# Rotary attention on one core: the sine product first with a semaphore of its own, and the second block's rotation ahead of the block transposes

## The chip, the cores and the metric

The kernel runs on one core of a Trainium2 chip. The metric is the device time of one execution in microseconds (us); lower is better. A core has five engines with queues of their own: TensorE (PE in the profile; PEld is its weight load), VectorE (DVE), ScalarE (ACT), GpSimd (POOL) and SyncE (SP), which here only issues transfers. Each engine takes its instructions strictly in the order in which they were written, and they meet at semaphores.

## The reference, cut to what matters

The program is a tower of two layers on 16 sequences ("batches") of 256 tokens with 256 features. Only its second part is touched, a causal attention with rotary positions, 16 heads of 16 features:

```
q = (x @ wq_w + wq_b).reshape(b, l, NH, HD)
k = (x @ wk_w + wk_b).reshape(b, l, NH, HD)
...
first, second = jnp.split(inputs, 2, axis=-1)
out = jnp.concatenate([first * cos - second * sin, second * cos + first * sin], axis=-1)
...
scores = jnp.einsum('bnqh,bnkh->bnqk', q, k) / scale
scores = jnp.where(causal, scores, jnp.finfo(scores.dtype).min)
attn = jax.nn.softmax(scores, axis=-1)
ctx = jnp.einsum('bnqk,bnkh->bnqh', attn, v)
```

The input of that part is the layer-normalised residual stream, and its output is added to the stream.

## The kernel before, in words

Everything is float32. `rotary_attention` (L1291) is one of three phases, with a barrier of all engines between them. It works batch by batch; a batch has 256 tokens, that is two blocks of 128 (t = 0, 1), and four steps (g = 0 to 3) of four heads each, numbered through as s = 4b + g. Batches 0, 1, 14 and 15 are written out, batches 2 to 13 are a loop over pairs. There is no scheduler: each engine's order is written by hand in its own `batch` function, and the work of batch b + 1 is prepared inside batch b.

The way of the rotated queries and keys of batch b + 1, all inside batch b:

- PE `qk_proj(b + 1, t)` (L1453) multiplies block t with the joint weights of queries and keys into a PSUM bank called QK0 or QK1. Three PSUM banks (`ring`) serve all such uses in a fixed seating (`SEATING`, L1260); `full` says that a bank is written, `free` that it has been read. QK0 sits in bank 0, in front of REC; QK1 sits in bank 1, in front of Y3.
- DVE `rotate(b + 1, t)` (L1634) reads the bank twice: `t1` = bank x cosines (L1638), `t2` = bank x sines (L1639); the second frees the bank. It stands in step 1 for t = 0 and in step 2 for t = 1.
- POOL `rope(b + 1, t)` (L1393) waits for the bank's `free`, adds the turned halves of `t2` to the bias table `rb` in two instructions (L1397, L1399), and then adds `t1` into `qpad` (L1402), which raises `qk_ready`. The two blocks follow one another on POOL.
- PE `slots(b + 1, 0)` and `slots(b + 1, 1)` (L1472, L1478) transpose `qpad` once both blocks are ready, and DVE `slots` (L1643) copies the two banks, KQ0 and KQ1, to `qkT`. PE `scores(b + 1, 0)` (L1482, L1489 and L1493) can start when KQ0 is copied and `pv(b, 0)`, which stands before it, is issued.

What else is on DVE: `masked` (L1651; L1657 and L1659) adds the causal mask to four heads' scores and takes the row extremes, 16 instructions per step, and waits for the scores; `late_blocks` (L1663, L1668) transposes 32x32 blocks of the exponentials for a way through DRAM (SP L1361 and L1365, `pT1`), which PE `pv` of the same step uses in the next batch; `survey_end` (L1698) finishes the statistics of batch b - 2 with two small aggregations (L1703) and a copy of the means, two elements for each partition, from one SBUF tensor to another (L1707); `weigh` (L1676, L1679) scales the context. ACT computes the exponentials (L1801, L1803) and copies transposed ones to SBUF (L1814).

Of the kernel before, what the change touches and what calls it, by code (L numbers as in the profile page):

```python
# [11 lines left out]
ALU = mybir.AluOpType  # L12
# [6 lines left out]
NT = T // P  # L19
# [8 lines left out]
def need(eng, sem, value):  # L28

    if isinstance(value, int) and value <= 0:  # L30
        return
    eng.wait_ge(sem, value)
# [1250 lines left out]
def seat(name, turn):  # L1283

    if isinstance(turn, int):
        return SEATS[name, turn]
    bank, n = SEATS[name, 2]
    return bank, turn * PER_TURN[bank] + (n - 2 * PER_TURN[bank])


def rotary_attention(nc, sem, a, H, k, kr):  # L1291

    with ExitStack() as ctx:
        sb = lambda name, shape, dt: ctx.enter_context(nc.sbuf_tensor("r_" + name, shape, dt))
        ps = lambda name, shape, dt: ctx.enter_context(nc.psum_tensor("r_" + name, shape, dt))
        s_ = lambda name: sem("r_" + name)
# [10 lines left out]
        t1 = sb("t1", [P, NT, 2 * D], F32)  # L1307
# [26 lines left out]
        rx_ready, cx_ready, biased = (s_(n) for n in ("rx_ready", "cx_ready", "biased"))  # L1334
        e_ready, e_chain, surveyed, s_seam, s_rstd, s_chain = (s_(n) for n in ("e_ready", "e_chain", "surveyed", "s_seam", "s_rstd", "s_chain"))
        z_turned, z_parted, z_moved = (s_(n) for n in ("z_turned", "z_parted", "z_moved"))
        p_passed, d_passed = s_("p_passed"), s_("d_passed")

        halves = lambda v: v.rearrange("p (h f d) -> p h f d", f=2, d=HALF)
        slot = lambda j, i: slice(32 * i - 16 * (j % 2) + 272 * j, 32 * i - 16 * (j % 2) + 272 * j + SLOT)  # L1340
# [12 lines left out]
        with nc.Block() as block:  # L1353
# [14 lines left out]
            @block.gpsimd  # L1368
            def _(pool):
                def inverse_deviation(b):  # L1370
                    need(pool, var, b)
                    carried(pool, p_passed)
                    pool.tensor_scalar(rs[:, :], mv[:, :, 1], EPS, None, ALU.add).then_inc(seam, 1)
                    pool.wait_ge(seam, b)
                    pool.tensor_tensor(rs[:, :], rs[:, :], mhalf[:, 0:NT], ALU.pow).then_inc(rstd, 1)

                def surveyed_deviation(b):

                    need(pool, surveyed, b + 1)
                    carried(pool, p_passed)  # L1380
                    pool.tensor_scalar(srs[:, :], smv[:, :, 1], EPS, None, ALU.add).then_inc(s_seam, 1)
                    need(pool, s_seam, b + 1)
                    carried(pool, p_passed)
                    pool.tensor_tensor(k["rs"][:, bass.ts(b, NT)], srs[:, :], mhalf[:, 0:NT], ALU.pow).then_inc(s_rstd, 1)

                def bias_rows(b):
                    need(pool, xn_ready, b)
                    for t in range(NT):
                        m = pool.tensor_tensor(H[:, bass.ds(b * NT + t, 1), :], H[:, bass.ds(b * NT + t, 1), :],
                                               bo[:, :], ALU.add)  # L1390
                    m.then_inc(biased, 1)

                def rope(b, t):  # L1393

                    bank, n = seat("QK%d" % t, b - 1)
                    need(pool, free[bank], n)
                    pool.tensor_tensor(halves(turned[:, t, :])[:, :, 0, :], halves(t2[:, t, :])[:, :, 1, :],  # L1397
                                       halves(rb[:, t, :])[:, :, 0, :], ALU.add)
                    pool.tensor_tensor(halves(turned[:, t, :])[:, :, 1, :], halves(t2[:, t, :])[:, :, 0, :],  # L1399
                                       halves(rb[:, t, :])[:, :, 1, :], ALU.add).then_inc(turn_chain, 1)  # L1400
                    pool.wait_ge(turn_chain, b * NT + t + 1)
                    pool.tensor_tensor(qpad[:, t, :, :, :, 0:AD].rearrange("p j g h d -> p (j g h) d"),  # L1402
                                       t1[:, t, :].rearrange("p (h d) -> p h d", d=AD),
                                       turned[:, t, :].rearrange("p (h d) -> p h d", d=AD), ALU.add
                                       ).then_inc(qk_ready, 1)

                def expand(b):

                    need(pool, inv_ready, b + 1)
                    carried(pool, p_passed)  # L1410
                    pool.tensor_copy(rx[:, :, :], spread_out(inv[:, :])
                                     ).then_inc(rx_ready, 1)

                def batch(b, odd, first, final):
                    if not first:
                        expand(b - 1)
                    if not final:
                        inverse_deviation(b + 1)
                        bias_rows(b + 1)
                        rope(b + 1, 0)  # L1420
                        rope(b + 1, 1)
                    if not (isinstance(b, int) and b < 2):
                        surveyed_deviation(b - 2)

                pool.memset(qpad[:, :, :, :, :, :], 0.0)
                pool.memset(vpad[:, :, :, :], 0.0).then_inc(consts, 1)
                pool.wait_ge(consts, 1)
                bias_rows(0)
                rope(0, 0)
                rope(0, 1)  # L1430
                batches(pool, batch)
                expand(B - 1)
                surveyed_deviation(B - 2)
                surveyed_deviation(B - 1)
# [175 lines left out]
            def _(dve):  # L1610
# [23 lines left out]
                def rotate(b, t):  # L1634

                    ps_in, done = emptied("QK%d" % t, b - 1)
                    need(dve, qk_ready, NT * (b - 1) + t + 1)
                    dve.tensor_tensor(t1[:, t, :], ps_in[:, :], cosT[:, t, :], ALU.mult)  # L1638
                    dve.tensor_tensor(t2[:, t, :], ps_in[:, :], sinT[:, t, :], ALU.mult).then_inc(done, 1)  # L1639

                def slots(b, g, turn):
                    ps_in, done = emptied("KQ%d" % g, turn)
# [8 lines left out]
                def masked(s, par, pair):  # L1651

                    need(dve, exp_done, 2 * (s - 2) + pair + 1)
                    need(dve, s_done, 2 * (s + 1))
                    carried(dve, d_passed)
                    for h in (2 * pair, 2 * pair + 1):
                        dve.tensor_tensor_reduce(sm[:, par, h, 0:T], psS[:, h, 0:T], mask1[:, :], -1.0, HIGHEST, ALU.add,  # L1657
                                                 ALU.min, nmx[:, par, h, 1:2])
                        m = dve.tensor_tensor_reduce(sm[:, par, h, T:T + P], psS[:, h, T:T + P], mask0[:, :], -1.0, HIGHEST,  # L1659
                                                     ALU.add, ALU.min, nmx[:, par, h, 0:1])  # L1660
                    m.then_inc(nmx_ready, 1)

                def late_blocks(s, par):  # L1663

                    need(dve, exp_done, 2 * (s + 1))
                    carried(dve, d_passed)
                    need(dve, z_parted, 16 * QB * (s - 1))
                    dve.transpose(zst[:, par, :, :].rearrange("p j (h a) -> p h j a", a=32),  # L1668
                                  pr[:, par, :, P:T].rearrange("p h (j b) -> p h j b", b=32)).then_inc(z_turned, 1)
# [50 lines left out]
                def batch(b, odd, first, final):  # L1720
                    s, late_start = b * AS, isinstance(b, int) and b < 2
                    masked(s, 0, 0)
                    if not first:
                        inverse_sums(b - 1)
                    masked(s, 0, 1)
                    if not first:
                        late_blocks(s - 1, 1)
                    if not final:
                        stats(b + 1)
                    slots(b, 2, b)  # L1730
                    if not final:
                        normalise(b + 1)
                    if not late_start:
                        residual(b - 2, b)
                    values(b, odd)

                    masked(s + 1, 1, 0)
                    masked(s + 1, 1, 1)
                    late_blocks(s, 0)
                    slots(b, 3, b)  # L1740
                    if not late_start:
                        survey(b - 2, b)
                    if not final:
                        rotate(b + 1, 0)

                    masked(s + 2, 0, 0)
                    masked(s + 2, 0, 1)
                    late_blocks(s + 1, 1)
                    if not late_start:
                        survey_end(b - 2)  # L1750
                    if not final:
                        rotate(b + 1, 1)
                    if first:
                        gates_and_decays()

                    masked(s + 3, 1, 0)
                    masked(s + 3, 1, 1)
                    if not final:
                        late_blocks(s + 2, 0)
                    if not first:  # L1760
                        weigh(b - 1, b)
                    if not final:
                        slots(b + 1, 0, b)
                        slots(b + 1, 1, b)
# [1153 lines left out]
```

## Time and profile before

| what | value |
|---|---|
| median of 3 runs | 1851.2 us (1849.43 to 1851.23) |
| the profiled execution: its time, and the span of its instructions | 1851.22 us, 1849.3 us |
| TensorE busy, share of the span | 1667.5 us, 90% |
| VectorE busy | 1402.6 us, 76% |
| ScalarE busy | 1120.9 us, 61% |
| GpSimd busy | 568.4 us, 31% |
| mean granted TensorE clock | 0.964 |
| rotary attention, first projection to last copy of means | about 1001 to 1429 us |

1.9 us of the execution lie around the span. In the views below, a timeline row gives the start, the duration, engine, line, operation, output<-input with shapes, how many instructions are merged, and in brackets how long the engine had been idle before it and what released it. Durations of one instruction and the distance to the next start differ a little, as an engine starts an instruction while the one before drains. [...]

### The profile page before, as it was taken

To read this page: it belongs to the slowest core of one execution; us is meant where nothing else is said; L and a number is where in the kernel's file an instruction comes from. 1 tells how busy PE (TensorE), PEld (TensorE's weight loads), DVE (VectorE), ACT (ScalarE), POOL (GpSimd) and SP (SyncE) were. 2 spreads that over 40 slices of the span, in tenths; PEclk is the share of its full clock that TensorE was granted. 3 is DMA by queue.
4 is the path that set the end of the run, shared out by engine and by line. 5 is a ranking of instruction groups with operands and counts; after the bars stand their busy time and mean duration, and the time that the engine had idled before them with its cause. 6 is when DMAs were issued, how large, how long until landed. Compare 5 with 4: busy or idle time off the path is not lost. (4 is left out here: it accounts for less than half of the span.)

```text
span 1849.3 us, 35537 instructions
## 1 busy us (share of the span) xinstructions
PE 1667.5 (90%) x10410; PEld 1205.1 (65%) x10410; DVE 1402.6 (76%) x4516; ACT 1120.9 (61%) x3170; POOL 568.4 (31%) x866
## 2 busy tenths in 40 slices
PE   5799999999999999999997889888886767998887
PEld 4577777777777777666665556666554335887444
DVE  4588888888888888453323888888995889898786
ACT  2355555555555555322221877777785877786897
POOL 4522332233222221300002333333340413443454
PEclk9799999999999999999998999999997889999998
DMA  4977666666666666320000233322331000000011
GB/s 149 199 232 202 196 196 193 193 197 197 197 189 193 197 194 187 123 78 1 1 0 1 75 87 82 84 84 80 86 90 43 1 1 1 1 1 1 18 35 41
DMA packets 153163, 190.67 MB, mean 103 GB/s; under 512 B 18129, under 2 KB 126161, under 8 KB 152785
## 3 DMA queue, kind: packets, MB, share of 16 engines
q1 hardware_dynamic: 151504, 185.12, 33.8%
q0 software_dynamic: 1536, 4.20, 1.6%
q8 instruction: 43, 0.70, 0.2%
q14 instruction: 80, 0.65, 0.1%
HBM read 103.79 MB, written 85.46 MB: 102 GB/s over the span
## 5 line engine op out<-in xcount | busy, mean ns | idle before, releaser
L573 ACT ACTIVATE t_pr<-t_sm,t_nmx 128x256 f32<-128x256 f32 x512 | 253.3, 496 | 85.3 <-DVE t_nmx L418 85.3
L418 DVE CUSTOM_DVE_ANT_0 t_sm<-t_ring,t_mask 128x256 f32<-128x256 f32 x512 | 181.7, 420 | 122.4 <-PE t_ring L318 96.3
L296 PE MATMUL t_ring<-t_xT,t_wqk 128*128 128x256 f32 x1024 | 234.0, 382 | 0.8 <-ACT t_xT L590 0.8
L296 PEld LDWEIGHTS t_ring<-t_xT,t_wqk 128*128 128x128 f32 x1024 | 196.6, 192 | 27.5 <-ACT t_xT L590 1.1
L436 DVE TENSOR_SCALAR t_pr<-t_pr,t_rsu 128x256 f32<-128x256 f32 x512 | 159.5, 383 | 0.0
L582 ACT ACTIVATE t_at<-t_ring,t_bv 128x256 f32<-128x256 f32 x128 | 53.6, 470 | 164.3 <-PE t_ring L351 164.3
L1008 ACT ACTIVATE m_hid<-m_psH,m_bias 128x512 f32<-128x512 f32 x64 | 44.0, 687 | 175.5 <-PE m_psH L929 175.5
L448 DVE STREAM_TRANSPOSE t_st<-t_pr 128x1024 f32<-128x1024 f32 x124 | 146.5, 1218 | 0.0
L1801 ACT ACTIVATE r_pr<-r_sm,r_nmx 128x256 f32<-128x256 f32 x256 | 127.8, 499 | 26.4 <-DVE r_nmx L1659 24.9
L351 PE MATMUL t_ring<-t_pT,t_vs 128*64 128x256 f32 x1024 | 126.9, 390 | 12.0 <-DMA t_pT<-t_blocks 9.9
L318 PE MATMUL t_ring<-t_qk 64*128 64x256 f32 x1024 | 132.6, 400 | 4.3 <-DVE t_qk L426 2.3
L306 PE MATMUL t_ring<-t_wv,t_xT 128*128 128x256 f32 x512 | 126.6, 390 | 0.0
L1657 DVE CUSTOM_DVE_ANT_0 r_sm<-r_psS,kr_mask 128x256 f32<-128x256 f32 x256 | 106.1, 415 | 25.7 <-PE r_psS L1493 22.0
L929 PE MATMUL m_psH<-m_xT,m_w 128*128 128x512 f32 x256 | 121.3, 597 | 3.4 <-ACT m_xT L1000 3.4
L362 PE MATMUL t_psO<-t_wo,t_at 128*128 128x256 f32 x512 | 121.6, 381 | 0.9 <-ACT t_at L582 0.9
L318 PEld LDWEIGHTS t_ring<-t_qk 64*128 64x128 f32 x1024 | 97.1, 193 | 38.9 <-issue 27.0
L939 PE MATMUL m_psO<-m_w,m_hid 128*128 128x256 f32 x512 | 121.3, 380 | 0.0
L939 PEld LDWEIGHTS m_psO<-m_w,m_hid 128*128 128x128 f32 x512 | 96.3, 190 | 37.6 <-issue 23.4
L1814 ACT ACTIVATE r_pT<-r_ring 128x512 f32<-128x512 f32 x128 | 71.7, 595 | 68.5 <-PE r_ring L1503 68.3
L646 POOL TENSOR_SCALAR t_rs<-t_mv 128x2 f32<-128x2 f32 x32 | 8.9, 277 | 339.2 <-DVE t_mv L489 231.7
L306 PEld LDWEIGHTS t_ring<-t_wv,t_xT 128*128 128x128 f32 x512 | 95.4, 196 | 24.1 <-issue 16.5
L351 PEld LDWEIGHTS t_ring<-t_pT,t_vs 128*64 128x64 f32 x1024 | 68.3, 138 | 62.0 <-issue 24.1
(316 smaller groups left out, 3916.8 us busy)
## 6 DMA issues: line engine op xcount, KB each, us to landing
t_blocks<-t_st SPq DMA_DIRECT2D x496, 128.0 KB, 2.3
t_pT<-t_blocks SPq DMA_DIRECT2D x124, 512.0 KB, 4.2
r_late<-r_zst SPq DMA_DIRECT2D x248, 64.0 KB, 1.8
r_pT<-r_late SPq DMA_DIRECT2D x62, 256.0 KB, 2.6
out_dram<-b_res SPq DMA_DIRECT2D x16, 256.0 KB, 2.1
t_tokb<-in_tok_x_dram SPq DMA_DIRECT2D x16, 128.0 KB, 4.5
m_w<-in_mlp_W_dram SPq DMA_DIRECT2D x2, 1024.0 KB, 8.7
m_braw<-in_ter_w_dram SPq DMA_DIRECT2D x2, 1024.0 KB, 12.0
```

The lines of the kernel that those rows point to most:

```text
L296: m = pe.matmul(out[:, i * T:(i + 1) * T], wqk[:, u, j, k, i * P:(i + 1) * P], xT[:, k, :], start=(k == 0), stop=(k == KB - 1))
L306: m = pe.matmul(out[:, t * 2 * P:(t + 1) * 2 * P], xT[:, k, :].rearrange("p (m t) -> p t m", t=NT)[:, t], wv[:, u, k, :], start=(k == 0), ...
L318: m = pe.matmul(outs[h][0][:, t * T:(t + 1) * T], qk[h * DH:(h + 1) * DH, i, 0, t * P:(t + 1) * P], qk[h * DH:(h + 1) * DH, i, 1, :], star ...
L351: m = pe.matmul(out[h * DH:(h + 1) * DH, i * T:(i + 1) * T], vs[:, u, k, c:c + DH], pT[:, u % 2, i, :, k, h * DH:(h + 1) * DH].rearrange(" ...
L362: m = pe.matmul(psO[:, t * D:(t + 1) * D], at[:, i, t * P:(t + 1) * P], wo[:, 2 * u + i, :], start=(u == 0 and i == 0 and t == 0), stop=(u ...
L418: m = dve.tensor_tensor_reduce(sm[:, i, j, :], ps_in[:, t * T:(t + 1) * T], mask[:, par, t, :], -1.0, UNSET, ALU.add, ALU.min, nmx[:, i, j ...
L436: m = dve.tensor_scalar(pr[:, par, i, j, :], pr[:, par, i, j, :], rsu[:, i, j:j + 1], None, ALU.mult)
L448: dve.transpose(st[:, par, i, :, :, :].rearrange("p j k (h a) -> p h j k a", a=32), pr[:, par, i, :, :].rearrange("p h (j b k) -> p (h j) ...
L573: m = nc.scalar.activation(pr[:, par, i, j, :], sm[:, i, j, :], ACT.Exp, bias=nmx[:, i, j:j + 1], scale=-1.0, accum_out=su[:, par, i, j:j ...
L929: m = pe.matmul(psH[:, j % 2, :], w1[:, kb, j * P:(j + 1) * P], xT[:, kb, :], start=(kb == 0), stop=(kb == KB - 1))
L939: m = pe.matmul(psO[:, t, :], hid[:, j % 2, t * P:(t + 1) * P], w2[:, j, :], start=(j == 0 and t % 2 == 0), stop=(j == FB - 1), skip_group ...
L1801: nc.scalar.activation(pr[:, par, h, 0:T], sm[:, par, h, 0:T], ACT.Exp, bias=nmx[:, par, h, 1:2], scale=-1.0, accum_out=su[:, 1, blk, h, f ...
```

## The change

Three edits, all inside `rotary_attention`; no instruction is added to or removed from the arithmetic.

1. DVE `rotate` issues the sine product first; it raises a new semaphore `sines`. The cosine product is second and frees the bank.
2. POOL `rope` waits for `sines` before its two adds, and for the bank's `free` only before the third instruction.
3. DVE issues `rotate(b + 1, 1)` right after the `masked` calls of step 2, ahead of `late_blocks(s + 1, 1)` and `survey_end(b - 2)`.

```
 def rope(b, t):
-    bank, n = seat("QK%d" % t, b - 1)
-    need(pool, free[bank], n)
+    need(pool, sines, b * NT + t + 1)
     pool.tensor_tensor(halves(turned...)...)
     pool.tensor_tensor(halves(turned...)...).then_inc(turn_chain, 1)
+    bank, n = seat("QK%d" % t, b - 1)
+    need(pool, free[bank], n)
     pool.wait_ge(turn_chain, b * NT + t + 1)
...
 def rotate(b, t):
-    dve.tensor_tensor(t1[:, t, :], ps_in[:, :], cosT[:, t, :], ALU.mult)
-    dve.tensor_tensor(t2[:, t, :], ps_in[:, :], sinT[:, t, :], ALU.mult).then_inc(done, 1)
+    dve.tensor_tensor(t2[:, t, :], ps_in[:, :], sinT[:, t, :], ALU.mult).then_inc(sines, 1)
+    dve.tensor_tensor(t1[:, t, :], ps_in[:, :], cosT[:, t, :], ALU.mult).then_inc(done, 1)
...
     masked(s + 2, 0, 0)
     masked(s + 2, 0, 1)
+    if not final:
+        rotate(b + 1, 1)
     late_blocks(s + 1, 1)
     if not late_start:
         survey_end(b - 2)
-    if not final:
-        rotate(b + 1, 1)
```

From here on lines of the changed kernel stand one lower than in the kernel before after the edit in `rope`.

The first place is VectorE's queue in step 2 of a loop batch, between the last `masked` of this step and the first of the next. Before (REGISTER_ALU and ISA rows of L32 are waits and register work):

```order
L1668 STREAM_TRANSPOSE r_zst<-r_pr 128x4x4x32
L1703 BN_AGGR r_smv<-r_st2 128x2 x2
L1707 REGISTER_ALU
L1707 COPY k_mean<-r_smv 128x2
L32 REGISTER_ALU x2
L1638 TENSOR_TENSOR r_t1<-r_ring1,kr_cosT 128x512
L1639 TENSOR_TENSOR r_t2<-r_ring1,kr_sinT 128x512
```

And in the changed kernel:

```order
L1639 TENSOR_TENSOR r_t2<-r_ring1,kr_sinT 128x512
L1640 TENSOR_TENSOR r_t1<-r_ring1,kr_cosT 128x512
L32 REGISTER_ALU
L1669 STREAM_TRANSPOSE r_zst<-r_pr 128x4x4x32
L1704 BN_AGGR r_smv<-r_st2 128x2 x2
L1708 REGISTER_ALU
L1708 COPY k_mean<-r_smv 128x2
```

The two products changed places with each other and went ahead of the transpose, the aggregations and the copy of the means.

The second place is GpSimd's queue in a loop batch, the `rope` of the second block and what follows it. Before:

```order
L32 ISA
L1397 TENSOR_TENSOR r_turned<-r_t2,kr_rb 128x32x8
L1399 TENSOR_TENSOR r_turned<-r_t2,kr_rb 128x32x8
L1401 REGISTER_ALU
L1402 TENSOR_TENSOR r_qpad<-r_t1,r_turned 128x32x16
L1381 TENSOR_SCALAR r_srs<-r_smv 128x2
```

And in the changed kernel:

```order
L1396 TENSOR_TENSOR r_turned<-r_t2,kr_rb 128x32x8
L1398 TENSOR_TENSOR r_turned<-r_t2,kr_rb 128x32x8
L32 ISA
L1403 TENSOR_TENSOR r_qpad<-r_t1,r_turned 128x32x16
L1381 TENSOR_SCALAR r_srs<-r_smv 128x2
```

The wait for the bank (L32 ISA) went from ahead of the first two adds to ahead of the third instruction; the instructions keep their order.

## Rows read from the trace of the kernel before

**Rows 1.** Waits, 1062.70 to 1390.12 us: engine, line, releaser: total us, times, longest.
```profile
POOL r_turned L1397 <- DVE r_t L1639: 104.0, 26, 6.2
...
PE r_ring L1478 <- POOL r_qpad L1402: 27.1, 13, 2.1
DVE r_sm L1657 <- PE r_psS L1493: 18.9, 12, 2.4
```

**Rows 2.** Windows: length, busy us (instructions) of five engines, granted clock, DMA.
```profile
1062.70:1390.12 327.42, 289.27 (x2704) 199.97 (x2703) 287.76 (x1210) 254.65 (x962) 120.27 (x169) 0.96 0.30 85
1114.23:1163.06 48.83, 42.81 (x420) 29.73 (x418) 44.23 (x187) 39.43 (x150) 18.49 (x26) 1.00 0.30 81
1291.58:1364.82 73.24, 64.28 (x628) 44.60 (x626) 66.37 (x280) 59.06 (x224) 27.77 (x39) 1.00 0.30 83
```

**Rows 3.** Timeline of VectorE, step 2 of batch 12 into batch 13.
```profile
1330.83 0.71 DVE L1668 STREAM_TRANSPOSE r_zst<-r_pr 128x512 f32<-128x512 f32 x1
...
1331.89 0.17 DVE L1707 COPY k_mean<-r_smv 128x2 f32 x1 [0.22 <-DVE r_smv L1703]
1332.09 0.69 DVE L1638 TENSOR_TENSOR r_t<-r_ring,kr_cosT 128x512 f32<-128x512 f32 x1
1332.70 0.68 DVE L1639 TENSOR_TENSOR r_t<-r_ring,kr_sinT 128x512 f32<-128x512 f32 x1
1333.29 0.41 DVE L1657 CUSTOM_DVE_ANT_0 r_sm<-r_psS,kr_mask 128x256 f32<-128x256 f32 x1
...
1336.14 0.65 DVE L1679 TENSOR_TENSOR r_at<-r_cx,r_ring 128x512 f32<-128x512 f32 x1
1337.03 1.29 DVE L1643 COPY r_qkT<-r_ring 128x512 f32<-128x512 f32 x2 [0.24 <-PE r_ring L1478]
1339.31 0.42 DVE L1657 CUSTOM_DVE_ANT_0 r_sm<-r_psS,kr_mask 128x256 f32<-128x256 f32 x1 [0.99 <-PE r_psS L1493]
```

**Rows 4.** Timeline of GpSimd, the second block's rope of the same batch.
```profile
1333.46 0.73 POOL L1397 TENSOR_TENSOR r_turned<-r_t,kr_rb 128x256 f32<-128x256 f32 x1 [1.91 <-DVE r_t L1639]
...
1334.94 1.27 POOL L1402 TENSOR_TENSOR r_qpad<-r_t,r_turned 128x512 f32<-128x512 f32 x1
```

**Rows 5.** Timeline of TensorE, the same stretch.
```profile
1329.68 1.45 PE L1458 MATMUL r_ring<-kr_wqk,r_xT 128*128 128x512 f32 x3
...
1336.34 1.09 PE L1478 MATMUL r_ring<-k_ident,r_qpad 128*128 128x128 f32 x8 [2.10 <-POOL r_qpad L1402]
...
1338.15 0.71 PE L1489 MATMUL r_psS<-r_qkT 32*128 32x256 f32 x8
1338.68 0.40 PE L1493 MATMUL r_psS<-r_qkT 32*128 32x128 f32 x8
```

**Rows 6.** Timeline of TensorE, the same scores of another batch at the lower clock.
```profile
1111.21 1.24 PE L1489 MATMUL r_psS<-r_qkT 32*128 32x256 f32 x8
1112.23 0.65 PE L1493 MATMUL r_psS<-r_qkT 32*128 32x128 f32 x8
```

**Rows 7.** SyncE's transfer of step 1's blocks, and the multiply that uses them.
```profile
1334.66 0.34 SPq L1365 DMA_DIRECT2D r_pT<-r_late  x1
...
1344.01 0.64 PE L1528 MATMUL r_psA<-r_pT,r_vpad 128*32 128x256 f32 x8
```

**Rows 8.** By source line: duration ns minimum/median/maximum, first and last start.
```profile
L1126 DVE TENSOR_SCALAR m_spread<-k_ident,k_wsc x2: 281/281/281, 835.8 to 836.0; 128x128 f32<-128x128 f32 x2
...
L1707 DVE COPY k_mean<-r_smv x16: 168/169/170, 1078.6 to 1428.6; 128x2 f32 x12, 128x2 f32<-128x2 f32 x4
```

**Rows 9.** Timelines: VectorE copies from SBUF to SBUF beside GpSimd adds, two places.
```profile
781.60 0.72 POOL L887 TENSOR_TENSOR kr_rb<-m_c 128x256 f32<-128x256 f32 x1 [10.48 <-DVE m_c L1072]
...
781.63 0.77 DVE L1075 TENSOR_SCALAR m_bvb<-k_ident,m_bvc 128x128 f32<-128x128 f32 x1
...
1032.67 0.76 POOL L1397 TENSOR_TENSOR r_turned<-r_t,kr_rb 128x256 f32<-128x256 f32 x1 [1.42 <-DVE r_t L1639]
...
1032.78 0.74 DVE L1715 TENSOR_SCALAR k_decays<-k_ident,k_decay 128x128 f32<-128x128 f32 x1
```

More of the change, by code:

```diff
@@ L1336, in rotary_attention @@
         z_turned, z_parted, z_moved = (s_(n) for n in ("z_turned", "z_parted", "z_moved"))
-        p_passed, d_passed = s_("p_passed"), s_("d_passed")
+        sines, p_passed, d_passed = s_("sines"), s_("p_passed"), s_("d_passed")
         halves = lambda v: v.rearrange("p (h f d) -> p h f d", f=2, d=HALF)
```

## The prediction

> **What bounds the kernel now.** Only rotary attention changes, so I read that phase alone: the waits first, to see who is late for whom, then windows cut at batch boundaries, then one batch on the timeline of each engine.
>
> The waits name one chain. In the 13 batches from 1062.70 us TensorE waits 27.1 us for GpSimd's `qpad`, 2.1 us in each, and VectorE waits 18.9 us for the scores [rows 1]. GpSimd itself waits 104.0 us for the sine product: it is idle, merely started late. The chain of batch 12 is: sine product starts 1332.70, GpSimd's three instructions 1333.46 to 1336.21, transposes 1336.34, `pv`, scores 1338.15 to 1339.08, `masked` of the next batch 1339.31 [rows 3 to 5]. From there VectorE runs almost without a gap to the next such wait.
>
> The windows show two lengths of batch. Two batches of 1114.23 and three of 1291.58 run wholly at a granted clock of 1.00 and last 24.42 us each; the 13 together take 327.42 us at 0.96 [rows 2]. [...]
>
> **What the edits move.** Times are in batch 12; M is the start of the next `masked`, now 1339.31.
>
> *Second rotation earlier.* It may start when the `masked` of step 2 ends, 1330.83 [rows 3], but needs QK1. That projection ends at 1331.13 (1329.68 + 1.45) [rows 5]. From the end of the scores to VectorE's start are 0.23 us (1339.08 to 1339.31); the hand-over costs between 0 and that, I take 0.1. So VectorE meets a new wait of 0.40 us (0.30 to 0.53), and the rotation starts at R = 1331.23. Behind this wait stand transpose, aggregations, copy and the next `masked`. QK0 is the same as before, since either product order takes 1.20 us to free the bank.
>
> *Sine first.* GpSimd starts 0.76 us after the sine product's start (1332.70 to 1333.46) [rows 3, 4], so at R + 0.76 = 1331.99 instead of 1333.46: 0.61 us from the swap, the rest from the move. The first block's rope also starts 0.61 us earlier and ends at 1330.9, so GpSimd is free. `qpad` is ready at R + 0.76 + 2.75 = 1334.74 instead of 1336.21, 1.47 us earlier. TensorE's transposes start at about 1334.87 and end near 1336. The wait for `free` before the third instruction costs nothing: the cosine product ends at R + 1.30, the third instruction comes at R + 2.24.
>
> *What is late next.* VectorE must finish `masked`, transpose and `weigh` before it copies KQ0. `weigh` starts 1336.14; a start follows about 0.60 us later (as 1332.70 to 1333.29), so the copy could start at 1336.74 now, and in fact starts at 1337.03 [rows 3]. The gain at the copy is at most 0.29 us, less what VectorE itself is delayed. Nearly all of the 1.47 us is cover that VectorE's own queue uses up.
>
> *The copy of the means.* Here I expect the loss. Two VectorE copies in this trace run beside a GpSimd add: each lasts 0.77 and 0.74 us and ends just after the add ends (782.40 against 782.32, 1033.52 against 1033.43) [rows 9], while the same shape alone takes 0.281 us [rows 8]. So a VectorE instruction of this kind that meets a running GpSimd add waits for its end. [...]
>
> Before, L1707 ran at 1331.89 with GpSimd idle (0.17 us). After, it stands in VectorE's queue at R + 1.21 (two products, 1332.09 to 1333.29 less rounding) + 1.06 (L1668 to L1707) = R + 2.27. GpSimd's third instruction starts at R + 2.24 (1332.70 to 1334.94) and ends at R + 3.51. A copy that started 0.03 us behind a GpSimd add was held (781.63 behind 781.60) [rows 9]. No row shows a two-element copy beside GpSimd, so the cost lies between 0 and 1.27 us; I take that it is held, ending 0.05 us behind GpSimd, at R + 3.56. Normally the next instruction starts 0.20 us after the copy's start (1331.89 to 1332.09), R + 2.47; held, it starts at about R + 3.58, 1.11 us later.
>
> *The sum for one full-clock batch.* `masked` of step 3 starts at 1331.23 + 3.58 = 1334.81 instead of 1333.29, +1.52. `weigh` and KQ0's copy shift with it: copy at 1336.74 + 1.52 = 1338.26, done 0.69 later, 1338.95. TensorE starts the scores 0.06 later and VectorE's `masked` 1.16 after that (1338.15 to 1339.31): M = 1340.17, +0.86. The batch takes 24.42 + 0.86 = 25.28 us. ScalarE gets its maxima 1.5 us later in step 3, but its exponentials still end before the scores.
>
> *Clock.* TensorE's idle stretch ahead of the scores is then about 2.2 us, as long as the 2.1 us that precede the low clock now; I keep eight batches in 13. The low clock no longer hits transposes and `pv` on the path, only scores: at most 0.74 us (1.67 - 0.93) if it falls at once, 0 if it falls after them. I take half, 0.37 x 8 = 3.0 us; the ends are 0 and 5.9 (9.6 if all 13).
>
> *Total.* 13 x 25.28 + 3.0 = 331.6 against 327.42: +4.2 us. Off go 0.6 us at the phase's start, where GpSimd also waits for the sine product, and about 0.7 us in batches 0 and 1, which have no survey. The first can gain only the 0.61 us of the swap in each, and batch 0's decay copies meet the rope as before. Sum +2.9: 1851.22 + 2.9 = 1854.1 us; the profiled execution is at the median, so the same holds for it.
>
> *Costs at nothing.* The transposes move 1.61 us later (1330.83 to R + 1.21), and with them SyncE's write and its transfer of 1334.66, to 1336.3; `pv` needs it at 1344.01 [rows 7], 7.7 us of cover. The next step's transpose also comes 1.5 us later, so SyncE's queue does not bunch. GpSimd's `surveyed_deviation` waits for the aggregations at R + 2.1, before its own turn.
>
> **Rivals.**
>
> [...]
> 2. *Held, and the low clock in every batch on the scores.* Price 0.74 x 13 = 9.6 instead of 3.0: **1861 us**. Slower. It decides from the point where the idle stretch ahead of the scores exceeds today's 2.1 us. For: 2.2 us. Against: five batches with 2.1 us kept the clock.
> 3. *The change doesn't do what it says*: QK1 is so late that the rotation starts where it did, at 1332.09, with the transpose behind it. With R = 1332.09 the held copy comes 0.86 us later in each batch, 11 us, 1865 us. Against: the projection's end, 1331.13. Negligible.
> 4. *Held in a part of the batches*, as hundredths decide: between, near **1845 us**.
>
> **How the numbers follow.** Copy held: 0.60, in it the low clock as taken or less 0.50, in every batch 0.10. Not held: 0.28. In part: 0.10. Rest 0.02. The forecast is the first, 1854.1 us; its own range is 1850 to 1861 (clock at 0 gives 1851.1, hand-over 0.13 either way gives 1.7 us). As both signs hold much, the range reaches over both: from 1834, a little below the first rival for its own hand-over, to 1861. A measurement of this kernel tells 0.2%, 3.7 us, from no change, so the same is 1847.5 to 1854.9. Of the held case half lies within and nearly all the rest above: faster 0.37 (0.28, most of the part case), same 0.33, slower 0.30.
>
> **What would show it.** Right: L1708 lasts about 1.3 us and ends with L1403; `masked` of step 3 starts 3.6 us behind the sine product; the wait of L1478 for GpSimd falls from 2.1 to below 1 us, and the wait of L1489 for the KQ0 copy appears with about 2.2 us. Wrong: L1708 stays at 0.17 us, then batches of 24.2 us all at clock 1.00. Step by step: DVE's wait for L1458 ahead of L1639 of 0.3 to 0.5 us; GpSimd 0.76 us behind the sine; `qpad` 1.5 us earlier. Should batches fall below 24 us, VectorE's queue was not the next bound.

## The result, and the profile of the changed kernel

| | before | changed |
|---|---|---|
| median (lowest to highest), 6 runs each | 1850.61 us (1848.88 to 1853.48) | 1839.95 us (1833.43 to 1842.93) |
| changed over before | | 0.9931 (95% interval 0.9911 to 0.9952) |
| the profiled execution, and its span | 1851.22, 1849.3 us | 1839.4, 1837.5 us |
| TensorE busy | 1667.5 us, 90% | 1657.0 us, 90% |
| VectorE busy | 1402.6 us, 76% | 1403.1 us, 76% |
| mean granted TensorE clock | 0.964 | 0.973 |

The change makes the kernel 0.7% faster. That is nearly my first rival, the copy of the means not held (1836.6 us), and not my forecast (1854.1 us). The stated range, 1834 to 1861 us, holds the result only because it reached over both outcomes; the forecast had the wrong sign.

**Where the time went.** The 13 batches from 1062.64 us, cut at the same instruction as [rows 2], each a window with its length, busy time of TensorE, its weight loads, VectorE, ScalarE and GpSimd, granted clock, DMA share and GB/s. First the changed kernel:

```profile
1062.64:1379.11 316.47, 279.21 (x2707) 192.59 (x2705) 287.51 (x1212) 255.76 (x963) 120.46 (x169) 1.00 0.32 87
```

Against [rows 2] they are 10.95 us shorter (327.42 - 316.47), which is all but 0.9 us of the 11.8 us between the two profiled executions. The granted clock is 1.00, the full one, throughout, where its mean was 0.96. All batches but the last two take 24.37 to 24.39 us. Before, five batches took 24.42 us each at 1.00, and the other eight (327.42 - 48.83 - 73.24) / 8 = 25.67 us, 1.26 us more. The trace of before shows what they had: eight stretches of about 3.4 us at a granted clock of 0.50, each beginning between 0.6 us before and 1.4 us behind the end of TensorE's wait for `qpad`. One runs from 1109.8 to 1113.1 us, behind the wait of 2.10 us that ends at 1108.76; the scores in it last 1.67 us (1111.21 to 1112.88) [rows 6] instead of 0.93 us [rows 5]. In the changed kernel there is no such stretch: that is 10.1 us. A full-clock batch took 24.42 us before, so the batch itself has become 0.04 us shorter, 0.5 us in 13; the last 0.4 us are the last two batches (24.29 and 24.04 us). The clock is not an accident of the profiled execution: the mean over the whole kernel is 0.971 to 0.977 in the six runs of the changed kernel and 0.961 to 0.970 in 29 runs of the kernel before.

**The waits**, 1060 to 1380 us (engine, line, releaser: total us, times, longest):

```profile
POOL r_turned L1396 <- DVE r_t L1639: 84.7, 26, 5.6
...
PE r_psS L1490 <- DVE r_qkT L1644: 16.3, 14, 1.2
...
PE r_ring L1479 <- POOL r_qpad L1403: 9.7, 13, 0.8
...
DVE r_sm L1658 <- PE r_psS L1494: 8.3, 12, 0.7
...
DVE r_t L1639 <- PE r_ring L1459: 4.4, 13, 0.3
```

TensorE's single wait of 2.1 us for `qpad` [rows 1] is now two: 0.75 us for `qpad` and 1.25 us for the copy of KQ0, with transposes and `pv` between. VectorE has the new wait for QK1, 0.34 us in each batch.

**The copy of the means.** The timeline of VectorE in step 2 of the same batch 12, which answers to [rows 3]:

```profile
1321.65 0.69 DVE L1639 TENSOR_TENSOR r_t<-r_ring,kr_sinT 128x512 f32<-128x512 f32 x1 [0.34 <-PE r_ring L1459]
1322.26 0.68 DVE L1640 TENSOR_TENSOR r_t<-r_ring,kr_cosT 128x512 f32<-128x512 f32 x1
1322.86 0.70 DVE L1669 STREAM_TRANSPOSE r_zst<-r_pr 128x512 f32<-128x512 f32 x1
1323.48 0.21 DVE L1704 BATCH_NORM_AGGREGATE r_smv<-r_st 128x2 f32<-128x6 f32 x2
1323.91 0.17 DVE L1708 COPY k_mean<-r_smv 128x2 f32 x1 [0.22 <-DVE r_smv L1704]
1324.27 0.42 DVE L1658 CUSTOM_DVE_ANT_0 r_sm<-r_psS,kr_mask 128x256 f32<-128x256 f32 x1 [0.18 <-issue]
...
1327.13 0.65 DVE L1680 TENSOR_TENSOR r_at<-r_cx,r_ring 128x512 f32<-128x512 f32 x1
1327.70 1.27 DVE L1644 COPY r_qkT<-r_ring 128x512 f32<-128x512 f32 x2
1329.66 0.42 DVE L1658 CUSTOM_DVE_ANT_0 r_sm<-r_psS,kr_mask 128x256 f32<-128x256 f32 x1 [0.69 <-PE r_psS L1494]
```

GpSimd beside it, which answers to [rows 4]:

```profile
1322.42 0.73 POOL L1396 TENSOR_TENSOR r_turned<-r_t,kr_rb 128x256 f32<-128x256 f32 x1 [1.00 <-DVE r_t L1639]
1323.11 0.73 POOL L1398 TENSOR_TENSOR r_turned<-r_t,kr_rb 128x256 f32<-128x256 f32 x1
1323.98 1.27 POOL L1403 TENSOR_TENSOR r_qpad<-r_t,r_turned 128x512 f32<-128x512 f32 x1
```

And TensorE, which answers to [rows 5]:

```profile
1325.39 1.09 PE L1479 MATMUL r_ring<-k_ident,r_qpad 128*128 128x128 f32 x8 [0.75 <-POOL r_qpad L1403]
...
1328.51 0.71 PE L1490 MATMUL r_psS<-r_qkT 32*128 32x256 f32 x8 [1.25 <-DVE r_qkT L1644]
```

With R = 1321.65, the start of the rotation, the copy starts at R + 2.26, where I had R + 2.27. It is not held: 0.17 us. GpSimd's third instruction starts at R + 2.33, where I had R + 2.24. The copy so falls into the pause of GpSimd between its second add (ends 1323.84) and its third instruction (1323.98), 0.07 us ahead of the latter.

### The profile page after: what moved, and what is told of

Its sections match the earlier page's. It is cut to its first block and busy times, and to the rows that moved or that the text cites. A ratio compares the mean times of both kernels' runs of the same rounds, so it can differ in the third digit from the quotient of the medians.

```text
span 1837.5 us, 35569 instructions
## 1 busy us (share of the span) xinstructions
PE 1657.0 (90%) x10410; PEld 1196.6 (65%) x10410; DVE 1403.1 (76%) x4516; ACT 1122.2 (61%) x3170; POOL 570.5 (31%) x866
## 5 line engine op out<-in xcount | busy, mean ns | idle before, releaser
L362 PEld LDWEIGHTS t_psO<-t_wo,t_at 128*128 128x128 f32 x512 | 97.2, 190 | 14.5 <-ACT t_at L582 1.6
```

What stands on the lines that cost most here:

```text
L362: m = pe.matmul(psO[:, t * D:(t + 1) * D], at[:, i, t * P:(t + 1) * P], wo[:, 2 * u + i, :], start=(u == 0 and i == 0 and t == 0), stop=(u ...
```

## The experiments

Two theories stood after the result. **Held**: a copy of two elements does wait for a running GpSimd instruction, as I forecast, and the changed kernel escapes that by some hundredths of a microsecond. **Not held**: an instruction as small as the copy of the means is never held by GpSimd. A second question was what the 11 us are: the clock alone, or something earlier as well. "Batches" below are the same 13 of each kernel's own trace, batch for batch. The ratio is against runs of the kernel before made together with the kernel of the row; their median is 1850.61 us for the changed kernel, 1853.15 us for e1 to e4 and 1853.84 us for e5 to e7. So kernels are compared by their ratios and batches, not by their medians.

| kernel | median us (n) | over before (95%) | 13 batches, us | a batch, us |
|---|---|---|---|---|
| changed kernel | 1839.95 (6) | 0.9931 (0.9911 to 0.9952) | 316.47 | 24.38 |
| e1 copy inside an add | 1841.16 (1) | | 318.01 | 24.48 |
| e2 copy nearer | 1845.04 (1) | | 316.91 | 24.41 |
| e9 copy behind | 1861.09 (1) | | 333.29 | 25.28 to 26.29, the last 24.17 |
| e5 move alone | 1846.11 (12) | 0.9962 (0.9945 to 0.9979) | 317.90 | 24.47 |
| e4 before, wait filled | 1839.59 (6) | 0.9928 (0.9902 to 0.9954) | 316.57 | 24.37 |
| e3 swap alone | 1834.81 (6) | 0.9903 (0.9876 to 0.9929) | 310.43 | 23.90 |
| e6 changed, statistics last | 1834.41 (4) | 0.9899 (0.9867 to 0.9931) | 309.21 | 23.64 and 24.06 |
| e7 swap, statistics last | 1835.43 (6) | 0.9899 (0.9875 to 0.9924) | 308.59 | 23.59 and 24.00 |

### The copy inside an add (e1)

```
 in step 2, behind rotate(b + 1, 1):
+    if not late_start:
+        survey_end(b - 2)
     late_blocks(s + 1, 1)
-    if not late_start:
-        survey_end(b - 2)
```

> The changed kernel with survey_end ahead of the block transposes in step 2, so that the copy of the means starts about 1.64 us behind the sine product, 0.15 us into GpSimd's second add (which runs from 1.46 to 2.19 us behind it). Theory A (a VectorE copy from SBUF to SBUF is held by a running GpSimd add, and the changed kernel's copy only fell into the gap between two GpSimd instructions): the copy lasts about 0.6 us instead of 0.17, and each loop batch is 0.3 to 0.5 us longer than 24.38. Theory B (a copy of two elements is never held): it stays at 0.17 us and the batch at 24.4 us.

VectorE, then GpSimd, of one batch:

```profile
1226.95 0.55 DVE L1708 COPY k_mean<-r_smv 128x2 f32 x1 [0.22 <-DVE r_smv L1704]
1227.41 0.70 DVE L1669 STREAM_TRANSPOSE r_zst<-r_pr 128x512 f32<-128x512 f32 x1
```

```profile
1226.74 0.73 POOL L1398 TENSOR_TENSOR r_turned<-r_t,kr_rb 128x256 f32<-128x256 f32 x1
1227.61 1.28 POOL L1403 TENSOR_TENSOR r_qpad<-r_t,r_turned 128x512 f32<-128x512 f32 x1
```

The copy lasts 0.55 us instead of 0.17 and ends at 1227.50, 0.03 us behind the add's end (1227.47). Two elements are held to the end of the add, like the 128x128 TENSOR_SCALARs of [rows 9] (0.77 and 0.74 us, ending 0.08 and 0.09 us behind the adds): "not held, ever" is refuted. The batch is only 0.10 us longer than in the changed kernel (expected 0.3 to 0.5 us), since VectorE loses the 0.18 us pause that it had behind the copy there.

### The copy nearer to the third instruction (e2), and behind it (e9)

e2 puts one memset of one element ahead of the copy, e9 four of them on tiles of their own. Nothing else reads them.

```
     need(dve, surveyed, b + 1)
     carried(dve, d_passed)
+    for i in range(4):
+        dve.memset(spare[i][:, :], 0.0)
     dve.tensor_copy(k["mean"][:, bass.ts(b, NT)], smv[:, :, 0])
```

> The changed kernel with one memset of one element put ahead of the copy of the means on VectorE, which moves the copy about 0.1 us later, from 0.07 us ahead of GpSimd's third rope instruction to a few hundredths behind it. Theory A: the copy lasts about 1.3 us and ends with that instruction, batches of 25.3 us or more. Theory B: the copy stays at 0.17 us, batches of 24.4 to 24.5 us.

> The changed kernel with four one-element memsets (four tiles of their own, nothing else uses them) ahead of the copy of the means on VectorE. One such memset took 0.08 us from start to the next start and left the copy 0.03 us ahead of GpSimd's third rope instruction; four should bring the last memsets and the copy 0.05 to 0.2 us behind its start. Theory A (a small VectorE instruction on SBUF that starts behind a running GpSimd instruction waits for its end; the changed kernel escaped only by 0.07 us): one of the memsets or the copy lasts 1.0 to 1.25 us and ends within 0.1 us of the third instruction's end; VectorE's masked of step 3 comes about 1.1 us later, the batch rises from 24.4 to 25.3-25.6 us, TensorE's idle stretch ahead of the scores to 2.2-2.4 us, and the whole kernel to 1851-1860 us, near what was forecast for the change. Theory B (the third instruction, which is twice as wide and reads other tiles, holds nothing so small; only the adds do): all last 0.06 to 0.17 us, the batch is 24.6-24.8 us and the kernel 1842-1846 us.

In e2 the copy still comes first, by 0.03 us, and lasts 0.17 us; the tie that I aimed at was missed:

```profile
1229.09 0.17 DVE L1710 COPY k_mean<-r_smv 128x2 f32 x1
1229.12 1.27 POOL L1404 TENSOR_TENSOR r_qpad<-r_t,r_turned 128x512 f32<-128x512 f32 x1
```

In e9 it comes behind. VectorE of e9:

```profile
1236.94 0.69 DVE L1640 TENSOR_TENSOR r_t<-r_ring,kr_sinT 128x512 f32<-128x512 f32 x1 [0.34 <-PE r_ring L1460]
...
1239.15 0.15 DVE L1710 MEMSET r_spare<- 128x1 f32 x4 [0.18 <-DVE r_smv L1705]
1239.32 1.25 DVE L1711 COPY k_mean<-r_smv 128x2 f32 x1
1240.48 0.41 DVE L1659 CUSTOM_DVE_ANT_0 r_sm<-r_psS,kr_mask 128x256 f32<-128x256 f32 x1
```

GpSimd and TensorE of e9:

```profile
1239.26 1.27 POOL L1404 TENSOR_TENSOR r_qpad<-r_t,r_turned 128x512 f32<-128x512 f32 x1
```

```profile
1244.70 0.71 PE L1491 MATMUL r_psS<-r_qkT 32*128 32x256 f32 x8 [2.16 <-DVE r_qkT L1645]
```

The copy starts 0.06 us behind GpSimd's third instruction, lasts 1.25 us and ends 0.04 us behind it. Here is where my forecast was to be found: the next `masked` at R + 3.54 (forecast R + 3.58), TensorE's wait ahead of the scores 2.16 us (forecast "about 2.2"), the batch 25.28 us where the clock holds (forecast 25.28). On one chip e9 took 1861.09 us against 1859.3 of the kernel before, one run each. The forecast was +2.9 us on that kernel; one run each is +1.8 us, where single runs of the kernel before spread from 1847.55 to 1861.12 us on that chip, so the batches are the better measure: 333.29 us, 5.9 more than before (forecast 4.2). The clock falls again, in six stretches of about 3.4 us at 0.50, each beginning 0.4 to 1.5 us behind the end of a wait of 2.16 us; behind the other six waits (five of 2.16 us and one of 2.08) it stays at 1.00. The stretches lie over the ends of windows, so that 11 of the 12 batches whose copy is held show a mean clock of 0.95 to 0.98. Against 25.28 us each these 12 take 5.8 us more, where I had 3.0 us for the low clock. Here are the second and the third window, with the stretch from 1116.8 to 1120.3 us across them:

```profile
1092.36:1117.65 25.29, 21.47 (x207) 14.87 (x206) 23.25 (x98) 19.69 (x74) 9.26 (x13) 0.98 0.32 84
1117.65:1143.91 26.26, 22.82 (x214) 16.17 (x212) 23.35 (x100) 19.83 (x75) 9.25 (x13) 0.95 0.31 80
```

Put together, the loop batches of these kernels give one rule for the copy and GpSimd's three `rope` instructions, without an exception in any row:

| kernel | copy starts, against the GpSimd instruction that it meets | it lasts | batches |
|---|---|---|---|
| changed | 0.06 to 0.08 us ahead | 0.17 us | 12 |
| e2 | 0.03 to 0.05 us ahead | 0.17 us | 12 |
| e9 | 0.03 to 0.06 us behind | 1.24 to 1.26 us | 12 |
| e1 and e5 | 0.20 to 0.21 us behind | 0.54 to 0.55 us | 12 each |

The last written-out batch fits as well: in e9 it starts 0.03 us ahead and lasts 0.17 us; in e1 and e5 0.13 us behind and lasts about 0.63 us. So in these rows the order of the two starts decides, and a distance of 0.03 us is enough for either side: 0.17 us for the copy that is first, 1.25 us for the one that is second. What the two engines contend for, no run shows.

The rule does not reach to every GpSimd instruction. In e6 and e7 (below) the copy of the means meets the small instruction that follows `rope`, L1381, and starts 0.02 to 0.04 us behind it in all 24 loop batches. It isn't held: it lasts 0.17 to 0.18 us and ends 0.03 to 0.05 us before that instruction does. One batch of e7:

```profile
1230.17 0.24 POOL L1381 TENSOR_SCALAR r_srs<-r_smv 128x2 f32<-128x2 f32 x1 [3.04 <-DVE r_smv L1704]
1230.20 0.18 DVE L1708 COPY k_mean<-r_smv 128x2 f32 x1 [0.22 <-DVE r_smv L1704]
```

So there the copy is the second to start, by the starts that the profile records, and doesn't wait. Why this instruction doesn't hold the copy, no run shows. So the order of two recorded starts some hundredths apart tells the outcome only for pairs of instructions that a trace has shown.

### The move alone (e5)

```
     masked(s + 2, 0, 1)
+    if not final:
+        rotate(b + 1, 1)
     late_blocks(s + 1, 1)
     if not late_start:
         survey_end(b - 2)
-    if not final:
-        rotate(b + 1, 1)
```

The cosine product stays first, and `rope` is that of before.

> Only the move: the second rotation ahead of the block transposes and survey_end, cosine product first as before, GpSimd waits for the freed bank. GpSimd starts 0.61 us later than in the whole change (1.37 us behind the rotation's start), qpad is ready about 0.95 us earlier than in the kernel before. VectorE still has the 0.34 us wait for the second projection and the 0.18 us gap behind the copy of the means. The copy (2.27 us behind the rotation's start) now falls into GpSimd's second add (2.07 to 2.79 us): held, it lasts about 0.6 us. Theory C (VectorE's queue bounds the batch, the clock stays up with the shorter wait): batches of 24.7 us, 0.3 above the whole change, and about 1844 us; without holding 24.4 us and 1840 us. If GpSimd's chain were the bound, the batches would be 0.6 us above the whole change, 25.0 us.

```profile
1232.40 0.54 DVE L1707 COPY k_mean<-r_smv 128x2 f32 x1 [0.22 <-DVE r_smv L1703]
1232.86 0.41 DVE L1657 CUSTOM_DVE_ANT_0 r_sm<-r_psS,kr_mask 128x256 f32<-128x256 f32 x1
```

```profile
1232.19 0.72 POOL L1399 TENSOR_TENSOR r_turned<-r_t,kr_rb 128x256 f32<-128x256 f32 x1
1232.99 1.27 POOL L1402 TENSOR_TENSOR r_qpad<-r_t,r_turned 128x512 f32<-128x512 f32 x1
```

```profile
1234.39 1.09 PE L1478 MATMUL r_ring<-k_ident,r_qpad 128*128 128x128 f32 x8 [1.27 <-POOL r_qpad L1402]
...
1237.08 0.71 PE L1489 MATMUL r_psS<-r_qkT 32*128 32x256 f32 x8 [0.81 <-DVE r_qkT L1643]
```

With GpSimd 0.6 us later the same copy meets the second add and is held. The batch is 0.09 us longer than in the changed kernel, as in e1 (24.47 us; expected 24.7). That GpSimd's chain is 0.6 us later doesn't show in the batch, which would be 25.0 us if that chain were the bound: behind the early rotation VectorE's queue bounds it. The wait is split as well (1.27 and 0.81 us) and the clock is kept (1.00 over the 13 batches), so most of the gain is there without the swap. The kernel gains 0.4% and not 0.7%, though its 13 batches explain only 1.4 us of that. In the profiled executions, which differ by 7.9 us, 4.5 us of the rest lie ahead of the touched phase: its first projection starts at 1007.37 us and not at 1002.83, behind code that is the same in both. Another 0.9 us lie between there and the 13 batches, and 1.0 us behind them. The intervals of the two ratios overlap as well, so I take the 1.4 us as the difference; the rest is not explained.

### The kernel before with its wait filled (e4)

```
+    out, done = claim("KQ%d" % g, turn)
+    if g == 0:
+        for i in range(14):
+            pe.transpose(out[:, 0:P], ident[:, :], ident[:, :])
     need(pe, qk_ready, NT * (b + 1))
-    out, done = claim("KQ%d" % g, turn)
```

Fourteen transposes of the identity go into the bank which the real transposes overwrite; for that TensorE claims the bank ahead of its wait for `qpad`. Nothing of the change is in.

> The kernel before, with 14 transposes of the identity issued by TensorE into the bank of KQ0 ahead of its wait for qpad (they are overwritten by the real ones). They fill 1.5 of the 2.1 us of waiting and change nothing else. If the change gains by keeping the clock (theory C), all batches last 24.4 us at a clock of 1.00 and the time is about 1840 us, equal to the changed kernel. If the change gains by GpSimd's earlier start itself, this kernel stays near 1850 us.

```profile
1227.44 1.73 PE L1477 MATMUL r_ring<-k_ident 128*128 128x128 f32 x14
1229.64 1.09 PE L1481 MATMUL r_ring<-k_ident,r_qpad 128*128 128x128 f32 x8 [0.47 <-POOL r_qpad L1402]
```

```profile
1063.16:1379.73 316.57, 298.83 (x2888) 212.19 (x2886) 287.54 (x1210) 255.73 (x963) 120.45 (x169) 1.00 0.31 87
```

At a clock of 1.00 work that computes nothing gives 316.57 us where the change gives 316.47, and 0.9928 where it gives 0.9931. So the whole gain of the change can be had by keeping TensorE's clock, and at full clock the batch of before was already as short (24.42 us, filled 24.37, changed 24.38).

### The swap alone (e3)

Edits 1 and 2 of the change, with `rotate(b + 1, 1)` left behind `survey_end(b - 2)`.

> Only the product order and the new semaphore; the second rotation stays behind the transposes and survey_end. GpSimd starts 0.61 us earlier, no new wait for QK1 on VectorE. If VectorE's queue is what bounds the batch once GpSimd is early (theory C), the KQ0 copy starts about 0.3 us earlier than in the kernel before, the scores about 0.6, and a batch lasts 23.8 us at full clock: shorter than the 24.38 of the whole change, about 1832 us in all. TensorE's wait for qpad is then 1.5 us. If instead that wait is what lets the clock fall (theory D: any wait above 1.25 us does it), about eight batches in 13 are still 0.7 to 1.2 us longer, 1840 us.

VectorE, GpSimd and TensorE:

```profile
1222.35 0.17 DVE L1708 COPY k_mean<-r_smv 128x2 f32 x1 [0.22 <-DVE r_smv L1704]
1222.54 0.69 DVE L1639 TENSOR_TENSOR r_t<-r_ring,kr_sinT 128x512 f32<-128x512 f32 x1
1223.15 0.68 DVE L1640 TENSOR_TENSOR r_t<-r_ring,kr_cosT 128x512 f32<-128x512 f32 x1
1223.75 0.42 DVE L1658 CUSTOM_DVE_ANT_0 r_sm<-r_psS,kr_mask 128x256 f32<-128x256 f32 x1
...
1227.17 1.28 DVE L1644 COPY r_qkT<-r_ring 128x512 f32<-128x512 f32 x2
```

```profile
1223.99 0.73 POOL L1398 TENSOR_TENSOR r_turned<-r_t,kr_rb 128x256 f32<-128x256 f32 x1
1224.87 1.28 POOL L1403 TENSOR_TENSOR r_qpad<-r_t,r_turned 128x512 f32<-128x512 f32 x1
```

```profile
1226.27 1.09 PE L1479 MATMUL r_ring<-k_ident,r_qpad 128*128 128x128 f32 x8 [1.58 <-POOL r_qpad L1403]
...
1228.08 0.71 PE L1490 MATMUL r_psS<-r_qkT 32*128 32x256 f32 x8
```

One wait of 1.58 us in each batch keeps the clock, too (1.00 over the 13 batches). VectorE has no wait for QK1, and no pause behind the copy: the sine product starts 0.19 us behind it. From `masked` of step 3 to the copy of KQ0 it takes 3.42 us (3.74 before), and from there to the scores 0.91 us (1.12 before): 0.53 us a batch, the 0.52 us from 24.42 to 23.90. The move costs what the changed kernel is slower than this one: 24.38 - 23.90 = 0.48 us, made, to within 0.01 us, of 0.42 us by which the rotation waits for QK1 (start to start), 0.17 us by which the next start behind the copy comes later (0.36, not 0.19 us), less 0.10 us as its scores follow the copy of KQ0 after 0.81 us.

### The statistics at the end of the batch (e6, e7)

e6 is the changed kernel, e7 is e3, each with `survey_end(b - 2)` as VectorE's last work of a batch.

> The whole change with survey_end moved to the end of VectorE's batch, behind the copies of KQ0 and KQ1, where it waits 0.69 us for scores. Theory C: step 2 loses 0.62 us of VectorE work ahead of the KQ0 copy and the 0.18 us gap, the stall of 0.34 us for the second projection stays: batches of 23.5 us and about 1828 us. If VectorE's queue is not the bound, the batch stays at 24.4 us.

> The swap of the products alone (rotation left behind the block transposes), and survey_end at the end of VectorE's batch. Against the swap alone (batches of 23.9 us) VectorE has 0.62 us less work ahead of the KQ0 copy, and the transposes cover the wait for the second projection. By VectorE alone 23.2 us; the exponentials of step 3 then end after the scores, so ScalarE may become the bound at 23.3 to 23.5 us. About 1825 us.

Both are better than the changed kernel in the batches (309.21 and 308.59 us), and as a whole not to be told from the swap alone. I had expected shorter batches. They alternate between two lengths. These are the starts of `masked` at the end of a long batch of e7 and of the short one behind it:

```profile
1207.01 0.42 DVE L1658 CUSTOM_DVE_ANT_0 r_sm<-r_psS,kr_mask 128x256 f32<-128x256 f32 x1 [0.62 <-ACT r_pr L1804]
...
1230.59 0.42 DVE L1658 CUSTOM_DVE_ANT_0 r_sm<-r_psS,kr_mask 128x256 f32<-128x256 f32 x1 [0.21 <-PE r_psS L1494]
```

In the long one VectorE waits 0.62 us for ScalarE's exponentials, in the short one 0.21 us for the scores; the difference is the 0.4 us by which the batches differ. By the profile the next limit of this loop so is ScalarE; no run tried it.

## Why the prediction was wrong, step by step

**What bounds the kernel now** stood: the wait for `qpad` was the one to split, and the 1.26 us of eight batches were the clock (e4: clock 1.00, 24.37 us a batch).

**Second rotation earlier** stood: the rotation waits for QK1, 0.42 us from start to start (forecast 0.40), 0.34 us in the row.

**Sine first** stood: GpSimd starts 0.77 us behind the sine product (0.76), and `qpad` is ready at R + 3.60 (forecast R + 3.51), the 0.09 us are those of the copy's step below.

**What is late next** stood: VectorE's queue uses up the cover. A batch at full clock gains 0.04 us, although `qpad` is ready 4.41 us ahead of the next `masked` (1325.25, 1329.66) and not 3.10 us (1336.21, 1339.31).

**The copy of the means** is the step that failed. That a copy of two elements is held is real (0.55 us in e1 and e5, 1.25 us in e9), though it was an assumption of mine: [rows 9] show TENSOR_SCALARs of 128x128 and not copies. Its price is right (e9: 1.25 us, batch 25.28), its place on VectorE is right (R + 2.26 against R + 2.27). Wrong is the start of GpSimd's third instruction, R + 2.24, taken from [rows 4] of before. There no wait for the bank stands between the second add and the third instruction, only register work of the loop. The change puts that wait there; it is met when GpSimd comes to it, and I priced it at nothing ("costs nothing"). Start to start the pair takes 0.79 to 0.82 us in the kernel before, in e4 and in e5, where the wait is ahead of the adds, and 0.85 to 0.89 us in the changed kernel, e1, e2, e3, e6, e7 and e9, where it is between; that is 32 pairs in each kernel, without an overlap. This 0.08 us, and 0.01 us each from the start of the adds and from the copy's own place, turned "0.03 us behind" into "0.07 us ahead". Whether the copy would have been held at 0.80 us, where it would be within 0.02 us of a tie, no run tried: I found no form in which the wait stands elsewhere and GpSimd keeps its start.

Apart from the size, I gave 0.60 to one side of a margin of 0.03 us, which was the difference of two sums of several rows each. I couldn't place them that closely, and let [rows 9] decide, which tell what happens behind and not which side it would be.

**The sum for one full-clock batch**: 25.28 us was forecast and 24.38 us came. For the case that came, the first rival had 24.16 us (VectorE late by the 0.40 us for QK1 alone: copy of KQ0 at 1337.14, scores at 1337.89, the next `masked` at 1339.05 and not 1339.31). Of the 0.22 us that it lacks, 0.06 us are the way from the copy of KQ0 to the scores (0.81 us, not 0.75), and 0.16 us are VectorE's pause behind the copy of the means: the next `masked` starts 0.36 us behind the start of that copy, not 0.20 us. The 0.20 us were read where a product follows the copy, 1331.89 to 1332.09 in [rows 3]; `masked` has waits and register work ahead of it, which the profile puts down as 0.18 us of issue and which the long product had covered before; no run took them out. In e5 the held copy covers them, in e1 the transpose that stands between.

**Clock** and **Total**: I kept eight batches at the low clock since I forecast a wait of 2.2 us, and priced each at half of 0.74 us, the scores of [rows 6] against those of [rows 5] (1.67 - 0.93); that half was a guess. In e9 the wait is 2.16 us and the low clock is there, six times, at 5.8 us together. With waits of 0.75 and 1.25 us it is gone, as the first rival said: the term that I put at 3.0 us is 0, where the kernel before paid 10.1 us. The error of 14.7 us in the profiled execution so is 12.2 us of batch length (13 batches of 25.28 us against 316.47 us) and 3.0 us of clock, less 0.4 us outside: there the change gained 0.9 us (forecast 1.3), and not where I put it. From the first projection to the first of the 13 batches it took 59.81 us (before 59.41); 0.5 us of the gain lie ahead of the phase and 0.8 us behind the 13 batches, no more than single executions differ by.

**Rivals.** The first (13 x 24.16 - 327.42 - 1.3 = -14.6 us, no low clock, the wait split into about 0.8 and 1.1 us) came, at 1839.95 us for its 1836.6 and with 0.75 and 1.25 us; the second (low clock in every batch) and the third (QK1 late by more) did not.

## What to carry to other kernels

Where the order of two engines' starts decides whether an instruction is held (here 0.17 us or 1.25 us, by 0.03 us to either side), look at that order and distrust any forecast in which the starts lie closer than 0.1 us, as mine missed one by 0.09 us: give both outcomes the same chance, and better, move the small instruction to where the other engine is idle for sure. Don't price a wait that is already met at nothing: on GpSimd it cost 0.08 us here, and the waits and register work ahead of VectorE's `masked` cost nothing behind a product of 0.68 us and 0.16 us behind a copy of 0.17 us. When a long wait of TensorE costs clock (here 1.26 us in each of 8 batches of 13, with waits of 2.1 us), splitting or filling it may be worth more than all that is moved, and a fill is a cheap test of how much of a gain is clock.

## What the hardware showed that I had not expected

- A copy of two elements for each partition is held for all that is left of a GpSimd `rope` instruction (1.25 us instead of 0.17), by being 0.03 to 0.06 us late; at 0.03 us early it costs nothing. Behind GpSimd's TENSOR_SCALAR on two elements, 0.02 to 0.04 us late, it was not held in 24 of 24 batches (e6, e7).
- A wait on a semaphore that is already met lengthened the time between the starts of two GpSimd instructions by 0.08 us (0.80 to 0.88 us), in all seven kernels that have it there.
- TensorE kept its full clock of 1.00 over one wait of 1.58 us in each batch (e3), and over 0.75 and 1.25 us with work between (changed kernel). With 2.1 us (before; 1.88 us in the last batch) it fell to 0.50 for about 3.4 us at 8 of 13 waits, with 2.16 us (e9; 2.08 us in the last) at 6 of 12.
